# Four orders for four kinds of attention block, with projections and feed-forward units placed product by product

### What is the reference?

```python
def _layer(x, wqkv, qs, ksc, wo, lg, lb, w1, b1, w2, b2):
    h = shift_token(x)                    # second half of the channels from the token before
    q, k, v = jnp.split(h @ wqkv, 3, axis=-1)          # 8 heads of 64
    q, k = rotary_xpos(l2norm(q) * qs, l2norm(k) * ksc)
    o = local_attention(q, k, v)          # window of 128, each sees itself and the window before
    x = x + o @ wo
    h = shift_token(x)
    mu = h.mean(-1, keepdims=True)
    var = h.var(-1, keepdims=True)
    h = (h - mu) / jnp.sqrt(var + 1e-05) * lg + lb
    a, g = jnp.split(h @ w1 + b1, 2, axis=-1)          # 682 each
    h = a * jax.nn.gelu(g, approximate=False)
    return x + h @ w2 + b2
```

### What does the change do?

Each kind of block gets its own list of operations on each of the three engines. A projection, a gate unit, a hidden unit and the side products can now be issued one product at a time (`kc`, or a list of one). The gelus wait each for its own gate unit, and one copy of transposed probabilities, `place_p(W, 0)`, stands between the fifth and the sixth gelu. The guards for the first and the last blocks move from `attend` into the helpers. In the diff below, the helpers that only gain a guard are left out, the other helpers are cut to two, and of each `attend` only the new text is shown: the old one is in the listing above.

```diff
-            def project(W, n, bank):
+            def project(W, n, bank, kc):
 
                 w, l = W % WIN, W // (nb * WIN)
-                for kc in range(2):
-                    at = w * P + 1 - kc
-                    mmi = pe.matmul(ps[:, bank, :], xs[:, kc, at:at + P], wqkv[l][:, kc, n * 512:n * 512 + 512],
-                                    start=kc == 0, stop=kc == 1)
-                return mmi
-
-            def queries(W):
+                at = w * P + 1 - kc
+                return pe.matmul(ps[:, bank, :], xs[:, kc, at:at + P], wqkv[l][:, kc, n * 512:n * 512 + 512],
+                                 start=kc == 0, stop=kc == 1)
...
-            def gate(m, j, beside):
-                if j == 0:
+            def gate(m, j, beside, kcs=(0, 1)):
+                if m < 0:
+                    return
+                if kcs[0] == 1:
+                    pass
...
-                for kc in range(2):
+                for kc in kcs:
                     mmi = pe.matmul(ps[0:HP, fbank(6 + j), :], w1[:, kc, 1, j, :], cn[:, kc, :], start=kc == 0, stop=kc == 1)
-                mmi.then_inc(g_full, 1)
+                if kcs[-1] == 1:
+                    mmi.then_inc(g_full, 1)
...
+            def attend(W):
+                m, c = half_of(W), W % 4
+                if c == 0:
+                    queries(W + 1, 0)
+                    queries(W + 1, 1)
+                    scores(W, 1)
+                    keys(W + 1, 0)
+                    scores(W, 2)
+                    keys(W + 1, 1)
+                    transpose_p(W, 0)
+                    scores(W, 3)
+                    values(W, 0)
+                    values(W, 1)
+                    attention_out(m, 0, (0,), True)
+                    transpose_p(W, 1)
+                    attention_out(m, 0, (1,), True)
+                    attention_out(m, 0, (2,), True)
+                    attention_out(m, 0, (3,), True)
+                    attention_out(m, 1, (0,), True)
+                    attention_out(m, 1, (1,), True)
+                    weigh(W, 0)
+                    weigh(W, 1)
+                    transpose_p(W, 2)
+                    attention_out(m, 1, (2,), True)
+                    transpose_p(W, 3)
+                    attention_out(m, 1, (3,), True)
+                    transpose_q(W + 1)
+                    weigh(W, 2)
+                    weigh(W, 3)
+                    transpose_k(W + 1)
+                    mean(m)
+                    scores(W + 1, 0)
+                elif c == 1:
+                    queries(W + 1, 0)
+                    queries(W + 1, 1)
+                    scores(W, 1)
+                    keys(W + 1, 0)
+                    variance(m)
+                    keys(W + 1, 1)
+                    transpose_p(W, 0)
+                    scores(W, 2)
+                    values(W, 0)
+                    values(W, 1)
+                    transpose_p(W, 1)
+                    scores(W, 3)
+                    gate(m, 0, True, (0,))
+                    gate(m, 0, True, (1,))
+                    gate(m, 1, True, (0,))
+                    weigh(W, 0)
+                    weigh(W, 1)
+                    transpose_p(W, 2)
+                    gate(m, 1, True, (1,))
+                    gate(m, 2, True, (0,))
+                    gate(m, 2, True, (1,))
+                    transpose_p(W, 3)
+                    gate(m, 3, True, (0,))
+                    gate(m, 3, True, (1,))
+                    gate(m, 4, True, (0,))
+                    gate(m, 4, True, (1,))
+                    transpose_q(W + 1)
+                    gate(m, 5, True, (0,))
+                    gate(m, 5, True, (1,))
+                    transpose_k(W + 1)
+                    weigh(W, 2)
+                    weigh(W, 3)
+                    scores(W + 1, 0)
+                elif c == 2:
+                    queries(W + 1, 0)
+                    queries(W + 1, 1)
+                    scores(W, 1)
+                    keys(W + 1, 0)
+                    keys(W + 1, 1)
+                    values(W, 0)
+                    transpose_p(W, 0)
+                    values(W, 1)
+                    scores(W, 2)
+                    hidden(m, 0, True, (0,))
+                    hidden(m, 0, True, (1,))
+                    hidden(m, 1, True, (0,))
+                    hidden(m, 1, True, (1,))
+                    hidden(m, 2, True, (0,))
+                    hidden(m, 2, True, (1,))
+                    scores(W, 3)
+                    transpose_p(W, 1)
+                    hidden(m, 3, True, (0,))
+                    hidden(m, 3, True, (1,))
+                    hidden(m, 4, True, (0,))
+                    weigh(W, 0)
+                    weigh(W, 1)
+                    transpose_p(W, 2)
+                    hidden(m, 4, True, (1,))
+                    transpose_p(W, 3)
+                    hidden(m, 5, True, (0,))
+                    transpose_q(W + 1)
+                    weigh(W, 2)
+                    weigh(W, 3)
+                    transpose_k(W + 1)
+                    hidden(m, 5, True, (1,))
+                    scores(W + 1, 0)
+                else:
+                    queries(W + 1, 0)
+                    scores(W, 1)
+                    values(W, 0)
+                    values(W, 1)
+                    scores(W, 2)
+                    transpose_p(W, 0)
+                    queries(W + 1, 1)
+                    scores(W, 3)
+                    transpose_p(W, 1)
+                    keys(W + 1, 0)
+                    ffn_out(m, 0, (0,), True)
+                    keys(W + 1, 1)
+                    ffn_out(m, 0, (1,), True)
+                    transpose_p(W, 2)
+                    weigh(W, 0)
+                    weigh(W, 1)
+                    ffn_out(m, 0, (2,), True)
+                    ffn_out(m, 0, (3,), True)
+                    ffn_out(m, 0, (4,), True)
+                    ffn_out(m, 0, (5,), True)
+                    ffn_out(m, 1, (0,), True)
+                    transpose_p(W, 3)
+                    ffn_out(m, 1, (1,), True)
+                    weigh(W, 2)
+                    weigh(W, 3)
+                    transpose_q(W + 1)
+                    ffn_out(m, 1, (2,), True)
+                    ffn_out(m, 1, (3,), True)
+                    ffn_out(m, 1, (4,), True)
+                    transpose_k(W + 1)
+                    ffn_out(m, 1, (5,), True)
+                    scores(W + 1, 0)
...
-            def gelus(m):
-                act.preload_act_table_set("gelu_and_others")
-                act.wait_ge(gv_done, done(m * HB + HB))
-                for j in range(HB):
-                    act.activation(gb_[:, j, :], gb_[:, j, :], ACT.Gelu).then_inc(ge_done, 1)
-                act.preload_act_table_set("natural_log_exp_and_others")
+            def gelu_table(m):
+                if m >= 0:
+                    act.preload_act_table_set("gelu_and_others")
+
+            def gelu(m, j):
+                if m < 0:
+                    return
+                act.wait_ge(gv_done, done(m * HB + j + 1))
+                act.activation(gb_[:, j, :], gb_[:, j, :], ACT.Gelu).then_inc(ge_done, 1)
+
+            def exp_table(m):
+                if m >= 0:
+                    act.preload_act_table_set("natural_log_exp_and_others")
...
+            def attend(W):
+                m, c = half_of(W), W % 4
+                if c == 0:
+                    exps(W, 0)
+                    exps(W, 1)
+                    exps(W, 2)
+                    place_p(W, 0)
+                    squares(W + 1)
+                    values(W)
+                    exps(W, 3)
+                    place_p(W, 1)
+                    inverse_norms(W + 1)
+                    place_p(W, 2)
+                    place_p(W, 3)
+                    place_q(W + 1)
+                    place_k(W + 1)
+                    squared_deviations(m)
+                elif c == 1:
+                    exps(W, 0)
+                    exps(W, 1)
+                    inverse_deviation(m)
+                    squares(W + 1)
+                    place_p(W, 0)
+                    scale_bias(m)
+                    exps(W, 2)
+                    values(W)
+                    place_p(W, 1)
+                    exps(W, 3)
+                    inverse_norms(W + 1)
+                    gate_out(m, 0)
+                    gate_out(m, 1)
+                    place_p(W, 2)
+                    gate_out(m, 2)
+                    place_p(W, 3)
+                    gate_out(m, 3)
+                    gate_out(m, 4)
+                    place_q(W + 1)
+                    place_k(W + 1)
+                    gate_out(m, 5)
+                elif c == 2:
+                    exps(W, 0)
+                    exps(W, 1)
+                    squares(W + 1)
+                    values(W)
+                    inverse_norms(W + 1)
+                    gelu_table(m)
+                    gelu(m, 0)
+                    gelu(m, 1)
+                    gelu(m, 2)
```

(191 more changed lines are left out.)

86 lines of the change are left out of this document (4 added, 82 removed).

### What does the profiler show before the change?

How to read it: one execution, slowest core, us unless ns; L and a number is a source line. 1 busy time by engine, 2 the same in 40 slices (tenths; PEclk the granted TensorE clock), 3 DMA queues, 4 the chain that set the end, 5 groups by cost and what they waited for, 6 DMA issues and landing times.

```text
span 6410.2 us, 146596 instructions
## 1 busy us (share of the span) xinstructions
PE 5903.5 (92%) x58112; PEld 2663.7 (42%) x58112; DVE 4155.1 (65%) x10780; ACT 3490.4 (54%) x6980; POOL 883.9 (14%) x1873
## 2 busy tenths in 40 slices
PE   8999999999999999986999999999999999999985
PEld 3443434343433434332444444444444444444432
DVE  5777777777777777764565655656565565655533
ACT  4666666666666666563545454554545545454532
POOL 2222222222222222220000000000000000000000
PEclk9999999999999999997999999999999999999997
DMA  3223233333323233321000000000000000000004
GB/s 68 49 50 65 51 61 52 62 52 55 56 49 65 49 63 53 56 40 61 11 11 11 14 7 14 11 11 14 19 18 7 14 11 11 14 7 14 11 22 143
DMA packets 137129, 232.17 MB, mean 36 GB/s; under 512 B 40476, under 2 KB 40604, under 8 KB 135680
## 3 DMA queue, kind: packets, MB, share of 16 engines
q1 hardware_dynamic: 136448, 222.83, 16.8%
HBM read 53.86 MB, written 33.55 MB: 14 GB/s over the span
## 4 chain that ended last, share of the span: by engine, by line
PE 69%; DVE 11%; ACT 10%; issue 8%; DMA 2%; SPq 0%; POOL 0%; POOLq 0%; DVEq 0%; ACTq 0%
PE ps L548 20%; PE ps L677 14%; PE ps L770 9%; PE ps L885 6%; PE ps L910 4%; PE ps L821 4%; PE ps L860 4%; PE ps L841 2%; ACT pt L1073 2%; DVE mc L1374 2%; PE ps L829 2%; ACT sm L1187 2%; ACT gates L1230 2%; PE ps L803 1%; DVE rr L1535 1%
## 5 line engine op out<-in xcount | busy, mean ns | idle before, releaser
L1073 ACT ACTIVATE pt<-ps 128x1024 f32<-128x1024 f32 (+7 forms) x2048 | 1235.7, 652 | 747.2 <-PE ps L548 525.1
L1370 DVE CUSTOM_DVE_ANT_0 junk<-ps,causal 128x128 bf16<-128x128 f32 (+3 forms) x2048 | 988.4, 487 | 439.8 <-PE ps L548 422.7
L548 PE MATMUL ps<-kt,qt 96*32 96x512 bf16 (+3 forms) x12288 | 1066.4, 332 | 100.1 <-DVE mc L1374 55.7
L677 PE MATMUL ps<-pt,ones 128*32 128x512 f32 (+3 forms) x6144 | 1150.9, 489 | 0.0
L677 PE MATMUL ps<-pt,vs 128*32 128x512 f32 (+3 forms) x3072 | 1147.1, 488 | 0.0
L677 PE MATMUL ps<-pt,va 128*32 128x512 f32 (+3 forms) x3072 | 1143.8, 487 | 0.5 <-POOL pt L1740 0.4
L548 PE MATMUL ps<-qt,kt 98*32 98x512 bf16 (+3 forms) x12288 | 827.8, 328 | 42.0 <-ACT pt L1073 32.7
L1374 DVE TENSOR_REDUCE mc<-ps 128x1 f32<-128x512 f32 x1024 | 704.2, 688 | 99.7 <-PE ps L548 77.1
L770 PE MATMUL ps<-wqkv,xs 128*128 128x512 f32 x1536 | 739.1, 614 | 13.8 <-DMA wqkv<-in_wqkv 13.8
L1740 POOL TENSOR_SCALAR_AFFINE_SELECT pt<-pt 128x256 f32<-128x256 f32 x1024 | 456.2, 446 | 2137.3 <-ACT pt L1073 2137.3
L1187 ACT ACTIVATE sm<-sm,mxw 128x256 f32<-128x256 f32 (+1 forms) x1024 | 496.7, 486 | 428.2 <-DVE mxw L1543 427.8
(11 more groups left out here) (147 smaller groups left out, 8584.5 us busy)
## 6 DMA issues: line engine op xcount, KB each, us to landing
qt<-part SPq DMA_DIRECT2D x768, 64.0 KB, 2.4
kt<-part SPq DMA_DIRECT2D x768, 64.0 KB, 2.5
ya<-wy SPq DMA_DIRECT2D x128, 128.0 KB, 2.3
yb<-wy SPq DMA_DIRECT2D x128, 128.0 KB, 2.3
xs<-between_phases SPq DMA_DIRECT2D x32, 512.0 KB, 3.8
between_phases<-xo SPq DMA_DIRECT2D x32, 512.0 KB, 2.8
xt<-in_x SPq DMA_DIRECT2D x16, 512.0 KB, 6.3
between_phases<-z SPq DMA_DIRECT2D x16, 512.0 KB, 2.8
```

Of the source, the lines that this page charges most:

```text
L548: mmi = pe.matmul(ps[32 * q:32 * q + 32, bank, lo:hi], weights[:, 32 * q:32 * q + 32], moving, start=start, stop=stop)
L677: mmi = pe.matmul(ps[32 * q:32 * q + 32, 4 + half, lo - half * 512:hi - half * 512], w, probs(kb)[:, i, lo - first(kb):hi - first(kb)], st ...
L1073: act.activation(probs(kb)[:, i, kb * P - first(kb):1024 - first(kb)], ps[:, 2 * i:2 * i + 2, :].rearrange("p a q -> p (a q)")[:, kb * P:1 ...
L1370: ins = dve.tensor_tensor_reduce(out=junk[:, bank - 6, 0:w], in0=ps[:, bank, 0:w], in1=causal[:, 512 - w:512], scale=1.0, scalar=NEG, op0= ...
```

### What were the times without the change?

| | before |
|---|---|
| median of 3 runs | 6410.7 us (6407.92 to 6411.48) |
| the profiled execution, its time | 6412.27 us |
| its span | 6410.2 us |
| TensorE busy | 5903.5 us (92%) |
| VectorE busy | 4155.1 us (65%) |
| ScalarE busy | 3490.4 us (54%) |
| GpSimd busy | 883.9 us (14%) |
| mean granted clock of TensorE | 0.974 of full speed |
| one table load of ScalarE, second phase | 1.283 us |
| one gelu of 114x512, second phase | 0.616 us |

### Faster or slower?

The kernel now needs 4.2% less time.

| | before | after |
|---|---|---|
| median of 4 runs | 6409.31 us (6407.14 to 6411.48) | 6141.16 us (6137.65 to 6143.95) |
| ratio, with its 95% interval | | 0.9581 (0.9565 to 0.9598) |
| the profiled execution, its time | 6412.27 us | 6143.95 us |
| its span | 6410.2 us | 6141.9 us |
| TensorE busy, whole span | 5903.5 us | 5830.0 us |

The kernel is 268 us faster. The two traces have the same number of instructions on every engine. The first 3,000 us are alike: 2801.50 us of TensorE before, 2802.11 us after. All of the gain lies in the second phase.

The account below looks back on a forecast made before the run. TensorE was taken to set the second phase's pace, its idle time bounding the gain at about 205 us. Terms of 45 + 45 + 15 make 105, with cold starts about 110 us off 6410.7: 6300 us, range 6230 to 6375.

Parts of the forecast that it names:

- units that no longer start cold: On TensorE in the second phase: slightly more gain on top of the 105 us, making about 110 us.
- TensorE sets the pace, and no work is saved: Second phase: TensorE is busy 280.32 of 300.00 us, VectorE 182.25, ScalarE 151.41; no arithmetic is removed or added.
- The idle time, about 205 us, is the most that an order can win back: Second phase: TensorE stands still 19.7 us per 300, about 205 us over 3,100 us, about 6.6 us per group.
- The wait for the scaled activations: First gate product: 57.8 us, 1.9 per group; with scalings ahead of the third exponential, about 0.3 stays, so 45 us go.
- The wait of the scores for the maxima: Scores on TensorE: the 37.2 us stays where the centring stands before them; a little moves into the finer pieces.
- The wait for the rotated rows: 36.8 us: shrinks in three kinds of block, in the third a two-step chain still ends about 1 us late; 15 off.
- Single products between producer and consumer: Waits for hidden units (17.1 us), for copies before the weighing (21.8 us) and smaller ones mostly go: about 45 us.
- The way to the slower side: Third kind of block: first probabilities copy about 4.3 us later, third maximum behind two gated units; about 6440 us, slower 0.09.

### Why was the prediction wrong?

The direction was right and the size was not: 6300 us was forecast, in 6230 to 6375, and 6141 us was measured. The main cause of the measured gain is that TensorE, the engine that sets the pace of the second phase, no longer waits: its idle time fell from 173.97 to 6.74 us in 2,700 us, about 195 us over the phase. The rest of the 268 us, 73 us, is busy time, and most of that is TensorE's clock, which no longer falls to half. The prediction had 105 us for idle time and about 5 us for units that no longer start cold, so it missed 90 us of the one and 68 us of the other.

- **TensorE sets the pace, and no work is saved: right.** With one ScalarE line of the new order moved back, a wait of 1.10 us per group of four blocks came up, 34 us over 31 groups, and the kernel took 36 us more (31 us by its gain over the kernel before beside it). What TensorE waits is what the kernel loses.
- **The idle time, about 205 us, is the most that an order can win back: this step failed.** The gain was 268 us. Busy time was taken as all but fixed, yet the granted clock fell to half in 26 of 27 groups, around the largest wait, for 3.4 us in 20 of them and for 6.8 us in 6. With two useless products put into that wait in the kernel before, and nothing else changed, the clock stayed at 1.00 in all but one of 28 groups and the kernel took 6354.7 instead of 6411.3 us. So the clock was worth about 57 us, where 5 us had been put down. Both signs were in the profile before: a mean clock of 0.98 in every 300 us of the phase, and gate matmuls of 660 ns where the hidden ones of the same shape took 604 ns. No run isolates the 16 us of busy time that are left.
- **The wait for the scaled activations: right place, mis-sized.** It was 57.8 us, and 45 were to go because a follow-up by hand left 0.3 us per group; by those numbers 48.5 us would have gone, not 45. All of it went; the scalings end 0.6 us ahead of the gate unit. The blocks with the gate units alone in the new order gave 165 us of the 268: this wait, the 1.2 us wait of the scores next to it, and the clock.
- **The wait of the scores for the maxima (37.2 us) was to stay: wrong.** All of it went. It stood in the same blocks, 2.6 us ahead of the other wait. In the kernel before VectorE takes the sums for the norms just before the third maximum there (one group: sums from 3984.18 us for 1.21 us, maximum at 3985.55 us). With that order and the old place of the scalings both put back into the new order, 0.5 of the 1.2 us of this wait and 1.9 us of the other returned, and the kernel took 6260.9 us, 120 us more (115 by its gain over the kernel before beside it). So this order is a part of the cause; no run isolates the rest. The prediction had looked for it in the centring, at the end of the block before.
- **The wait for the rotated rows (36.8 us), of which 15 were to go: too low.** All of it went. In the blocks with hidden units, where a delay of 1 us was forecast, the second of the two steps ends at 4036.66 us and the transposition starts at 4037.03 us, right behind a product.
- **Single products between producer and consumer, 45 us: right mechanism, mis-sized.** The waits that they were meant to cover came to 65 us before (17.1, 21.8, 20.6 and 5.9 us), and none is left. With the two products of each unit back together in the new order the kernel took 6227.0 us, 86 us more than after, of which 78 us are idle time in waits of 0.2 to 0.8 us. Before the runs I had given that up for at most 16 us, and was wrong there.
- **The way to the slower side, the copy of probabilities behind a table load and five gelus: did not happen.** The copy ends at 4028.95 us, and the transposition that needs its bank is issued at 4030.01 us, behind other work. The delay was real, and lay in slack of 1.1 us. Its price did not fit its words either: over 4 us per group beyond what is won would have been more than 6530 us, and 6440 us is the forecast plus 4.5 us per group.

One habit stands behind the failed estimates: each wait was discounted for what might remain, though a forecast cannot tell a wait of 0.3 us from slack of 0.6 us (my later forecasts of three waits, 1.4, 0.9 and 2.3 us, were off by 0.3 to 0.4 us). And the largest cost of the wait beside the wait itself, the clock, was not in the list of waits at all.

### What carries over to other kernels?

When TensorE sets the pace, read the granted clock and the mean of equal matmuls beside the waits: a clock below 1.00 inside a busy phase is time that the idle column doesn't show, and here it went with the waits around it. A wait can cost more than its length, so the waits around which the clock falls come first; where they can't be removed, a useless product in one of them may pay, as it did here with 57 us. An order is worth placing down to single products (0.86 us each by their starts in the timeline) when the waits to be covered are 0.5 to 0.8 us long. Each kind of block here had gains of its own: 165 us in the blocks with the gate units, 101 us in the other three.

### What did the runs show of the hardware that was not expected?

- The granted clock fell around stretches in which TensorE was partly idle, and equal waits had unequal costs. Waits of 0.2, 1.2 and 1.9 us, with short batches between them, lowered it in 26 of 27 groups, in one of them while TensorE was waiting and in another more than a microsecond after it had begun to work again. Waits of 0.5 and 1.9 us with 0.7 us of work between them lowered it in 20 of 28 groups, for 3.4 us each time, and a single wait of 1.1 us in none of 29. With the largest wait filled, waits of 0.2 and 1.3 us lowered it once in 28 groups. No run has a single wait of 1.9 us there, so whether it takes a second wait beside it is not shown.
- Useless work made the kernel faster: the two products took 1.9 us of TensorE per group, and the group took 1.8 us less (56.6 us over 31 groups).
- The first of GpSimd's small products for the norms took 345 ns in the mean after and 216 ns before, for the same operation and shape. From 3100 to 5850 us no wait of TensorE for it shows, and no run tells why it was longer.
